# Linear attention and a routed feed-forward layer on 8 cores: gate rows of two experts from TensorE, the others by DMA; shorter routing; two more weight chunks split ahead

## The chip, the cores and the metric

The kernel runs on the 8 cores of one Trainium2 chip, all with the same program: each pair of cores holds one sequence of 1024 tokens, and each core computes the output of 512 of them. Nothing is exchanged between cores. The metric is the device time of the slowest core in microseconds (us), the median of several executions. A profile is one further execution; its span runs from the first to the last instruction of the slowest core, and the TensorE clock that the chip granted is given with it (1.00 is full speed, 2.4 GHz).

## The reference, cut to what matters

```python
x = x + attention(layernorm(x))          # q softmax over the head, k softmax over the sequence
x = x + ffn(layernorm(x))

def ffn(h):                              # h: [tokens, 256]
    scores = sigmoid(h @ gate_w.T)       # 16 experts in 4 groups of 4
    sc = scores + bias_e
    # group score: sum of the two largest of its four; keep the 2 best groups
    # (others set to 0), then the 4 best experts of what is left
    w = scores[picked]; w = w / (w.sum() + 1e-20) * 2.5
    routed = sum over experts e of  w_e * (relu(h @ up_e.T) ** 2) @ down_e.T
    shared = (relu(h @ shared_up.T) ** 2) @ shared_down.T    # 512 hidden units
    return routed + shared
```

All 16 experts are computed for all tokens, with weight 0 where an expert was not picked. Inputs and outputs are float32.

## The kernel before, in words

A core has 8 tiles of 128 tokens, 4 of them its own. The attention part (normalisation, keys, queries, state, output projection, residual x1) fills the first 50 us of the profile; the feed-forward part follows.

**Feed-forward part.** Hidden units are worked in 20 chunks of 128: chunks 0 to 3 are the shared units (SHARED = 4), chunk 4 + e is expert e. For chunk j, `up(j)` is 6 matmuls of 128x512 on TensorE (PE): the product of weights and tokens with each operand split into a high and a low float32r part, three passes over two halves of the channels. `down(j)` is 6 more, accumulating over all chunks into banks 5 and 6. PE's order is written out by hand: the first three chunks by halves of the tokens, then `up` up to chunk 6, `down(0)`, `g_turn`, `down(1)`, `up(7)`, `down(2)`, `down(3)`, and then `up(s)` and `down(s - 4)` in turn from s = 8.

**Between up and down.** For a shared chunk ScalarE (ACT) does relu into `u`, squares it into a bank of y, and copies it rounded to float32r into `y_hi` (`relu`, `square`, lines L617, L627, L631). For an expert VectorE (DVE) does both steps of `weigh(j)`: `u` = relu(hidden) times the expert's gate row (L933), then relu(hidden) times `u` into the y bank (L937, which raises `rooted`); ACT only copies to `y_hi` (L631). DVE makes the rest `y_lo` (`y_low(j)`, L944). DVE's order is `weigh(j)`, then `y_low(j - 1)`. The hidden bank of chunk j is used again by chunk j + 4, so `up(8)` waits for `rooted` of chunk 4, the first expert.

**Gate rows.** A gate row holds expert e's weight for each of the 512 tokens, in all 128 partitions. Routing (`route_scores`, `route_group`, `route_pick` on DVE, L872 to L918, 64 elements per partition in most of its operations) ends with `r_root` and raises `weight_done`. PE transposes it to 16x512 (`g_turn`, L450), ACT copies that to `g_chan` (`g_out`, L644) and issues from its own queue a DMA to `g_dram` in HBM (L647). SyncE (SP) waits for that DMA and reads the rows back, each broadcast to 128 partitions, in five loads (`G_LOADS`, L252): expert 0, experts 1 to 3, 4 to 7, 8 to 11, 12 to 15, into two buffers of four rows (`xn` and `e_tok`, free by then).

**Weights.** SP loads the chunks' weights two at a time (`f_load`, L241, 512 KB) into 4 slots of `raw_f`; ACT splits off the high part of a chunk (`f_split_hi`, L600), GpSimd (POOL) the low part (`f_split_lo`, L1036). `f_load(n)` for n of 4 and more waits until the low parts of both chunks of load n - 4 are made:

```python
def f_load(load):
    if load >= SLOTS:
        for j in range((load - SLOTS) * PER_LOAD, (load - SLOTS + 1) * PER_LOAD):
            sp.wait_ge(*f_lo_done(j))
```

So `f_load(8)` waits for the low parts of chunks 8 and 9, `f_load(9)` for those of chunks 10 and 11. ACT makes the high parts of chunks 0 to 5 before the feed-forward part, and that of chunk j + 6 (AHEAD = 6) behind `square(j)`.

**What sets the order around the change.** Each engine runs its instructions in the order of the program, and an engine that waits holds up everything behind it; this is so for SP too, which only waits and issues DMAs. SP's order is `f_load` 0 to 7, the gate loads 0 to 2, `f_load` 8 and 9, the gate loads 3 and 4, and the output.

Of the kernel before, what the change touches and what calls it, by code (L numbers as in the profile page):

```python
# [21 lines left out]
P = 128  # L22
# [17 lines left out]
G_LOADS = ((0, 1), (1, 4), (4, 8), (8, 12), (12, 16))  # L40


def layer_kernel(nc, x, weights, rows, columns, masks, out):
# [16 lines left out]
    with ExitStack() as ctx:  # L60
# [47 lines left out]
        r_half = sb("r_half", [P, 2, OWN * EG, 2])  # L108
        r_pair = sb("r_pair", [P, OWN * EG, 3])
# [6 lines left out]
        r_root = sb("r_root", [P, 1, OWN, E])  # L116
# [69 lines left out]
        gT_full, gT_out, g_saved = sem("gT_full"), sem("gT_out"), sem("g_saved")  # L186
        g_spread = [sem(f"g_spread{k}") for k in range(len(G_LOADS))]
# [32 lines left out]
        def _(sp):  # L220
# [48 lines left out]
        def _(pe):  # L269
# [175 lines left out]
            def g_turn():  # L445
                pe.wait_ge(weight_done, 1)

                pe.wait_ge(*hid_read(HID_BANKS.index(GATE_BANK)))
                for t in range(OWN):
                    mm = pe.transpose(bank[0:E, GATE_BANK, t * P:(t + 1) * P], r_root[:, 0, t, :], ident)  # L450
                mm.then_inc(gT_full, 1)

# [21 lines left out]
            def up(j):  # L474
# [5 lines left out]
                if HID_BANKS[j % len(HID_BANKS)] == GATE_BANK:  # L480

                    pe.wait_ge(gate_exp, 1)
                    if j >= len(HID_BANKS):
                        pe.wait_ge(gT_out, 1)
# [75 lines left out]
        def _(act):  # L560
# [112 lines left out]
            f_split_hi(0)  # L673
            k_exponent(0)
# [10 lines left out]
            f_split_hi(1)  # L685
            f_split_hi(2)
# [4 lines left out]
            f_split_hi(3)  # L691
# [4 lines left out]
            f_split_hi(4)  # L696
            ln_root("o1")
            f_split_hi(5)
# [9 lines left out]
            for j in range(CH):  # L708
# [4 lines left out]
                if j + AHEAD < CH:  # L713
                    f_split_hi(j + AHEAD)
                if j == 2:
                    g_out()

        @block.vector
        def _(dve):
# [158 lines left out]
            def route_group():  # L878

                by_group = r_list[:, :, 0:E].rearrange("p t (g e) -> p t g e", e=EG)  # L880
                pairs = r_half[:].rearrange("p h (t g) e -> p h t g e", g=EG)

                v.tensor_tensor(pairs[:, 0], by_group[:, :, :, 0::2], by_group[:, :, :, 1::2], ALU.max)
                then(v.tensor_tensor(pairs[:, 1], by_group[:, :, :, 0::2], by_group[:, :, :, 1::2], ALU.min))
                v.tensor_tensor(r_pair[:, :, 0:2], r_half[:, 0], r_half[:, 1], ALU.add)
                then(v.tensor_tensor(r_pair[:, :, 2], r_half[:, 0, :, 0], r_half[:, 0, :, 1], ALU.add))
# [17 lines left out]
            def route_pick():  # L904
# [13 lines left out]
                v.scalar_tensor_tensor(out=r_root[:, 0], in0=r_root[:, 0], scalar=ROUTED_SCALE,  # L918
# [205 lines left out]
```

## Time and profile before

| What | Value |
| --- | --- |
| Median of 3 runs (lowest, highest) | 124.39 us (123.68, 124.61) |
| The profiled execution's own time | 124.18 us |
| Its span on the slowest core (core 5) | 122.4 us |
| Spans of the 8 cores | 116.3 to 122.4 us |
| Busy: PE, DVE, ACT, POOL | 104.3, 83.6, 50.7, 37.1 us |
| Mean granted clock of the 8 cores | 0.944 to 0.971 |

The 1.8 us between the execution's own time and its span lie before the first and behind the last instruction. Busy times are sums over the whole span, and they hide where an engine waits: PE is busy 85% of the span. The profiled core is the slowest one, and where the cores differ is read from the same views of the other cores.

### The profile page before, as it was taken

Reading aid. Unit: us, or ns where it says so; the run is one execution under the profiler, and the core shown is the slowest. Engines: PE = TensorE matmul, PEld = TensorE weight load, DVE = VectorE, ACT = ScalarE, POOL = GpSimd, SP = SyncE. Lnnn points to the kernel's source line nnn. Section 1 sums busy time; section 2 is a strip of 40 time slices with the busy share of each in tenths; the row PEclk is TensorE's granted clock in tenths of the full one; section 3 lists DMA queues with packets and bytes.
Section 4 is the critical chain, followed back from the end, with each engine's and each line's share of the span. In section 5 each row is a group of like instructions: output and inputs, shape, how many; then the busy total and the mean of one; then the engine's idle time right before and its main releaser. Section 6 shows DMA issues by size and latency. Waiting matters only on the chain.

```text
span 122.4 us, 1650 instructions; the slowest of 8 cores (116.3 to 122.4 us)
## 1 busy us (share of the span) xinstructions
PE 104.3 (85%) x566; PEld 87.9 (72%) x566; DVE 83.6 (68%) x204; ACT 50.7 (41%) x104; POOL 37.1 (30%) x35
## 2 busy tenths in 40 slices
PE   6912999979999799699999990199999999999990
PEld 6901679869996598599976770178888888888860
DVE  0827969996994789952899220489999776677621
ACT  4115637096363244255892830155564441111100
POOL 0004090713994144000062440047576540000000
PEclk9998559999999999999999999559999999999999
DMA  3799994000005310500004219982936200000004
GB/s 130 111 289 179 328 336 181 8 0 0 0 0 174 107 70 0 171 0 0 0 0 98 90 14 96 383 344 50 356 137 244 99 0 0 0 0 0 0 0 171
DMA packets 4071, 12.74 MB, mean 104 GB/s; under 512 B 592, under 2 KB 720, under 8 KB 3680
## 3 DMA queue, kind: packets, MB, share of 16 engines
q1 hardware_dynamic: 4032, 12.62, 34.2%
q8 instruction: 4, 0.07, 0.2%
q10 hardware_dynamic: 32, 0.03, 0.1%
q14 instruction: 3, 0.02, 0.1%
HBM read 12.09 MB, written 0.56 MB: 103 GB/s over the span
## 4 chain that ended last, share of the span: by engine, by line
PE 57%; DVE 20%; DMA 12%; ACT 5%; issue 2%; SPq 1%; DVEq 0%; ACTq 0%
PE bank L502 18%; PE bank L458 17%; PE bank L362 6%; DMA raw_k<-weights 5%; DMA xn<-g_dram 5%; PE bank L291 4%; PE bank L281 2%; PE bank L354 2%; DVE root L746 2%; PE bank L432 2%; DVE x_tok L846 1%; DMA g_dram<-raw_k 1%; ACT e_chan L584 1%; DVE x_tok L1023 1%; PE bank L273 1%
## 5 line engine op out<-in xcount | busy, mean ns | idle before, releaser
L1036 POOL TENSOR_TENSOR w_lo<-raw_f,w_hi 128x512 fp32r<-128x512 f32 x20 | 26.2, 1311 | 44.5 <-ACT w_hi L600 44.5
L631 ACT ACTIVATE xT_hi<-bank 128x512 fp32r<-128x512 f32 x20 | 12.0, 599 | 28.5 <-DVE bank L937 28.4
L458 PE MATMUL bank<-f_hi,w_hi 128*128 128x512 f32 (+1 forms) x46 | 13.8, 382 | 5.6 <-DVE bank L937 5.5
L944 DVE TENSOR_TENSOR xT_lo<-bank,xT_hi 128x512 fp32r<-128x512 f32 x20 | 13.5, 681 | 2.8 <-ACT xT_hi L631 2.8
L458 PEld LDWEIGHTS bank<-f_hi,w_hi 128*128 128x128 f32 x46 | 8.1, 194 | 7.6 <-issue 6.6
L458 PE MATMUL bank<-f_hi,w_lo 128*128 128x512 f32 (+1 forms) x46 | 13.4, 372 | 0.0
L458 PE MATMUL bank<-f_lo,w_hi 128*128 128x512 f32 (+1 forms) x46 | 13.3, 372 | 0.0
L502 PE MATMUL bank<-xT_hi,w_hi 128*128 128x512 f32 x40 | 13.0, 404 | 0.0
L502 PE MATMUL bank<-xT_lo,w_hi 128*128 128x512 f32 x40 | 12.6, 392 | 0.1
L502 PE MATMUL bank<-xT_hi,w_lo 128*128 128x512 f32 x40 | 12.6, 392 | 0.0
L600 ACT ACTIVATE w_hi<-raw_f 128x512 fp32r<-128x512 f32 x20 | 12.3, 622 | 0.0
L933 DVE SCALAR_TENSOR_TENSOR e_chan<-bank,xn 128x512 f32<-128x512 f32 x8 | 5.5, 689 | 9.1 <-DMA xn<-g_dram 6.9
L937 DVE SCALAR_TENSOR_TENSOR bank<-bank,e_chan 128x512 f32<-128x512 f32 x16 | 11.2, 699 | 0.5
L273 PE MATMUL bank<-ones_c 128*128 128x128 f32 x60 | 8.8, 313 | 1.1 <-DVE eps_c L948 1.1
L458 PEld LDWEIGHTS bank<-f_hi,w_lo 128*128 128x128 f32 x46 | 8.5, 195 | 1.5
L458 PEld LDWEIGHTS bank<-f_lo,w_hi 128*128 128x128 f32 x46 | 8.5, 195 | 1.5
L273 PEld LDWEIGHTS bank<-ones_c 128*128 128x128 f32 x60 | 8.5, 227 | 1.1 <-DVE eps_c L948 1.1
L502 PEld LDWEIGHTS bank<-xT_hi,w_lo 128*128 128x128 f32 x40 | 7.7, 193 | 1.7
L502 PEld LDWEIGHTS bank<-xT_lo,w_hi 128*128 128x128 f32 x40 | 7.4, 188 | 2.1 <-DVE xT_lo L944 0.5
L502 PEld LDWEIGHTS bank<-xT_hi,w_hi 128*128 128x128 f32 x40 | 7.7, 195 | 1.6
L362 PE MATMUL bank<-e_tok,xn 128*128 128x128 f32 x64 | 7.6, 275 | 0.0
L281 PE MATMUL bank<-mask_c,xn 128*128 128x128 f32 x16 | 3.3, 342 | 4.9 <-ACT xn L572 2.7
(140 smaller groups left out, 171.8 us busy)
## 6 DMA issues: line engine op xcount, KB each, us to landing
raw_f<-weights SPq DMA_DIRECT2D x10, 512.0 KB, 6.2
e_tok<-g_dram SPq DMA_DIRECT2D x2, 1024.0 KB, 7.6
x_tok<-x SPq DMA_DIRECT2D x4, 256.0 KB, 5.1
xn<-g_dram SPq DMA_DIRECT2D x1, 1024.0 KB, 6.0
xn<-g_dram SPq DMA_DIRECT2D x1, 768.0 KB, 8.5
out<-x_tok SPq DMA_DIRECT2D x2, 256.0 KB, 2.1
row_c<-rows SPq DMA_DIRECT2D x1, 392.0 KB, 8.0
raw_k<-weights SPq DMA_DIRECT2D x1, 256.0 KB, 6.7
```

The costliest lines, as they stand in the source:

```text
L273: pe.matmul(bank[:, at, 0:P], ones_c[:], ones_c[:], start=True, stop=True)
L281: mm = pe.transpose(bank[:, XT_BANK[h][c], t * P:(t + 1) * P], xn[:, h * OWN + t, c * P:(c + 1) * P], ident)
L291: mm = pe.matmul(bank[:, K_BANK[h][c], :], w[:, at:at + P], a[:, k, h * TOK:(h + 1) * TOK], start=first, stop=last)
L362: mm = pe.matmul(bank[:, XE_BANK[c][k], c * P:(c + 1) * P], xn[:, t, k * P:(k + 1) * P], e_tok[:, t, c * P:(c + 1) * P], start=t == 0, sto ...
L458: mm = pe.matmul(bank[:, HID_BANKS[j % len(HID_BANKS)], tokens], w[:, at:at + P], a[:, k, tokens], start=n == 0, stop=n == 3 * KC - 1)
L502: mm = pe.matmul(bank[:, DOWN_BANKS[c], :], w[:, col:col + P], part[:, j % HB, :], start=j == 0 and n == 0, stop=j == CH - 1 and n == 2)
L600: a.activation(w_hi[:, f_columns(j)], f_raw(j), ACT.Copy).then_inc(f_w_hi, 1)
L631: a.activation(y_hi[:, j % HB, :], y, ACT.Copy).then_inc(y_hi_done, 1)
L933: v.scalar_tensor_tensor(out=u[:, j % HB, :], in0=hid, scalar=0.0, in1=g_of(e), op0=ALU.max, op1=ALU.mult).then_inc(weighed, 1)
L937: v.scalar_tensor_tensor(out=bank[:, Y_BANKS[j % YR], :], in0=hid, scalar=0.0, in1=u[:, j % HB, :], op0=ALU.max, op1=ALU.mult).then_inc(ro ...
L944: v.tensor_tensor(y_lo[:, j % HB, :], bank[:, Y_BANKS[j % YR], :], y_hi[:, j % HB, :].bitcast(F32), ALU.subtract).then_inc(y_lo_done, 1)
L1036: g.tensor_tensor(w_lo[:, f_columns(j)], f_raw(j), w_hi[:, f_columns(j)].bitcast(F32), ALU.subtract).then_inc(f_w_lo, 1)
```

## The change

Three things are changed.

**Gate rows.** PE makes the gate rows of experts 0 and 1 itself: `g_rows(e)` multiplies the column e of `r_root`, broadcast to 128 columns, with the identity, 4 matmuls of 128x128 into bank 6 (e = 0) or 5 (e = 1), and ACT copies the bank to the expert's row (`g_rows_copy`). The transposed gates use bank 5 in place of 7. `G_LOADS` becomes experts 2 and 3, 4 to 7, 8 to 11, 12 to 15. The DMA to `g_dram` moves from ACT's queue to SP's, and on SP `f_load(8)` and `f_load(9)` move ahead of it.

**Routing.** The sums of pairs in a group are made directly (six of them, three operations) in place of minima and maxima and three sums (four operations); picking and multiplying by the score is one operation in place of two; the added 1e-20 is a seventeenth element of the sum in place of an operation.

**Order.** ACT splits chunks 1 and 2 right behind chunk 0, and later chunks two further ahead in its list, so that chunks 6 and 7 are split before the feed-forward part and nothing is split behind `square(0)` and `square(1)`; POOL makes the low parts of chunks 1 and 2 between its softmax operations. PE does `gate(0)` ahead of the first products; `g_turn` and `g_rows` stand among `up(3)` to `up(6)`, ahead of `down(0)`, which now waits for both copies of the rows.

```diff
-G_LOADS = ((0, 1), (1, 4), (4, 8), (8, 12), (12, 16))
+PE_SPREAD = 2
+G_LOADS = ((PE_SPREAD, 4), (4, 8), (8, 12), (12, 16))
+G_BANK, SPREAD_BANK = 5, (6, 5)
...
-            for load in range(8):
+            for load in range(10):
                 f_load(load)
-            for n in range(3):
+            sp.wait_ge(gT_out, 1)
+            sp.dma_start(g_dram, g_chan).then_inc(g_saved, 16)
+            for n in range(len(G_LOADS)):
                 g_load(n)
-            f_load(8)
-            f_load(9)
-            g_load(3)
-            g_load(4)
...
+            def g_rows(e):
+
+                if SPREAD_BANK[e] == G_BANK:
+                    pe.wait_ge(gT_out, 1)
+                for t in range(OWN):
+                    mm = pe.matmul(bank[:, SPREAD_BANK[e], t * P:(t + 1) * P],
+                                   r_root[:, t, e:e + 1].broadcast_to([P, P]), ident, start=True, stop=True)
+                mm.then_inc(g_rows_full, 1)
...
             def down(j):
                 if j == 0:
 
-                    pe.wait_ge(x1T_out, KC)
+                    pe.wait_ge(g_rows_out, PE_SPREAD)
...
             warm(6, GATE_BANK)
-            up_by_half(0, range(EARLY - 1))
+            gate(0)
+            up_by_half(0, range(1))
             f_turn(1)
-            up_by_half(0, range(EARLY - 1, EARLY))
-            for h in range(2):
-                gate(h)
+            up_by_half(0, range(1, EARLY))
+            gate(1)
             up_by_half(1, range(EARLY))
 
-            for j in range(EARLY, 2 * SHARED - 1):
-                up(j)
+            up(EARLY)
+            up(EARLY + 1)
+            g_turn()
+            g_rows(0)
+            up(EARLY + 2)
+            g_rows(1)
+            up(EARLY + 3)
             down(0)
-            g_turn()
             down(1)
...
-                a.activation(g_chan, bank[0:E, GATE_BANK, :], ACT.Copy).then_inc(gT_out, 1)
-
-                act.wait_ge(gT_out, 1)
-                act.dma_start(g_dram, g_chan).then_inc(g_saved, 16)
+                a.activation(g_chan, bank[0:E, G_BANK, :], ACT.Copy).then_inc(gT_out, 1)
+
+            def g_rows_copy(e):
+                act.wait_ge(g_rows_full, e + 1)
+                a.activation(g_of(e), bank[:, SPREAD_BANK[e], :], ACT.Copy).then_inc(g_rows_out, 1)
...
                 square(j)
-                if j + AHEAD < CH:
-                    f_split_hi(j + AHEAD)
                 if j == 2:
                     g_out()
+                    g_rows_copy(0)
+                if j == 3:
+                    g_rows_copy(1)
+                if 2 <= j < CH - AHEAD:
+                    f_split_hi(j + AHEAD)
...
-                then(v.tensor_scalar(r_pick[:], r_left[:, :, 0:E], -NONE, None, ALU.is_equal))
-                then(v.tensor_tensor(r_root[:, 0], r_score[:], r_pick[:], ALU.mult))
-                then(v.tensor_reduce(r_sum[:, 0, :], r_root[:, 0], AX.X, ALU.add))
-                then(v.tensor_scalar(r_sum[:, 0, :], r_sum[:, 0, :], 1e-20, None, ALU.add))
+                picked = r_root[:, :, 0:E]
+                then(v.scalar_tensor_tensor(out=picked, in0=r_left[:, :, 0:E], scalar=-NONE, in1=r_score[:],
+                                            op0=ALU.is_equal, op1=ALU.mult))
+
+                then(v.tensor_reduce(r_sum[:, 0, :], r_root[:], AX.X, ALU.add))
                 then(v.reciprocal(r_sum[:, 1, :], r_sum[:, 0, :]))
...
             for j in range(2):
                 pool.wait_ge(q_top_done, j + 1)
                 g.tensor_tensor(heads(j), heads(j), of_heads(q_top, j), ALU.subtract).then_inc(q_less, 1)
+                if j == 0:
+                    pool.wait_ge(k_shift, KC)
+                f_split_lo(j + 1)
```

On SP, the rows from the fifth weight load to the gate loads stood like this before. `raw_f<-weights` is a load of two chunks, `xn<-g_dram` and `e_tok<-g_dram` are gate loads:

```order
L241 DMA raw_f<-weights 128x1024 [waits f_w_lo] x4
L252 DMA xn<-g_dram 128x512 [waits g_saved]
L252 DMA xn<-g_dram 128x1536
L252 DMA e_tok<-g_dram 128x2048
L241 DMA raw_f<-weights 128x1024 [waits f_w_lo] x2
L252 DMA xn<-g_dram 128x2048 [waits weighed]
L252 DMA e_tok<-g_dram 128x2048 [waits weighed]
```

The same place of SP now, with the store of the gates to HBM (`g_dram<-raw_k`) in it:

```order
L243 DMA raw_f<-weights 128x1024 [waits f_w_lo] x6
L260 DMA g_dram<-raw_k 16x512 [waits gT_out]
L254 DMA xn<-g_dram 128x1024 [waits g_saved]
L254 DMA e_tok<-g_dram 128x2048
L254 DMA xn<-g_dram 128x2048 [waits weighed]
L254 DMA e_tok<-g_dram 128x2048 [waits weighed]
```

All six waiting weight loads stand ahead of the store now, and the store ahead of every gate load; before, the last two weight loads stood behind the first three gate loads, and the store was ACT's.

On ACT, from `square(0)` (`bank<-e_chan`, then `xT_hi<-bank`) to the gates (`raw_k<-bank`), before:

```order
L627 ACTIVATE bank<-e_chan 128x512 [waits relu_done]
L631 ACTIVATE xT_hi<-bank 128x512 [waits squared]
L600 ACTIVATE w_hi<-raw_f 128x512 [waits f_in3]
L617 ACTIVATE e_chan<-bank 128x512 [waits hid_full] x2
L627 ACTIVATE bank<-e_chan 128x512 [waits y_lo_done,relu_done]
L631 ACTIVATE xT_hi<-bank 128x512 [waits squared]
L600 ACTIVATE w_hi<-raw_f 128x512 [waits f_in0]
L644 ACTIVATE raw_k<-bank 16x512 [waits gT_full]
L647 DMA g_dram<-raw_k 16x512 [waits gT_out]
```

And now, from `square(1)` on; `xn<-bank` is the copy of a gate row that PE made:

```order
L638 ACTIVATE bank<-e_chan 128x512 [waits relu_done]
L642 ACTIVATE xT_hi<-bank 128x512 [waits squared]
L628 ACTIVATE e_chan<-bank 128x512 [waits hid_full] x2
L638 ACTIVATE bank<-e_chan 128x512 [waits y_lo_done,relu_done]
L642 ACTIVATE xT_hi<-bank 128x512 [waits squared]
L655 ACTIVATE raw_k<-bank 16x512 [waits gT_full]
L659 ACTIVATE xn<-bank 128x512 [waits g_rows_full]
L611 ACTIVATE w_hi<-raw_f 128x512 [waits f_in0]
```

The split (`w_hi<-raw_f`) behind `square(1)` is gone, that behind `square(2)` stands behind the gates and the first row, and no DMA is issued by ACT.

On PE, from the last shared wait of `up(6)` to the transposes of the gates (`mask_c,r_root`, 16x128), before:

```order
L458 MATMUL bank<-f_hi,w_hi 128x512 [waits relu_done,f_w_lo,f_w_hi]
L458 MATMUL bank<-f_hi,w_hi 128x512
L458 MATMUL bank<-f_hi,w_lo 128x512 x2
L458 MATMUL bank<-f_lo,w_hi 128x512 x2
L502 MATMUL bank<-xT_hi,w_hi 128x512 [waits y_hi_done,x1T_out]
L502 MATMUL bank<-xT_hi,w_hi 128x512
L502 MATMUL bank<-xT_hi,w_lo 128x512 x2
L502 MATMUL bank<-xT_lo,w_hi 128x512 [waits y_lo_done]
L502 MATMUL bank<-xT_lo,w_hi 128x512
L450 MATMUL bank<-mask_c,r_root 16x128 [waits relu_done,weight_done]
```

And now, from the end of `up(4)` to the start of `up(6)`, where `mask_c,r_root` with 128x128 are the gate rows:

```order
L467 MATMUL bank<-f_lo,w_hi 128x512 x2
L450 MATMUL bank<-mask_c,r_root 16x128 [waits x1T_out,weight_done]
L450 MATMUL bank<-mask_c,r_root 16x128 x3
L458 MATMUL bank<-mask_c,r_root 128x128 x4
L467 MATMUL bank<-f_hi,w_hi 128x512 [waits relu_done,f_w_lo,f_w_hi]
L467 MATMUL bank<-f_hi,w_hi 128x512
L467 MATMUL bank<-f_hi,w_lo 128x512 x2
L467 MATMUL bank<-f_lo,w_hi 128x512 x2
L458 MATMUL bank<-mask_c,r_root 128x128 [waits gT_out]
L458 MATMUL bank<-mask_c,r_root 128x128 x3
L467 MATMUL bank<-f_hi,w_hi 128x512 [waits relu_done,f_w_lo,f_w_hi]
```

`g_turn` stood behind three more pieces of work (`up(5)`, `up(6)`, `down(0)`) than now, and 8 matmuls of 128x128 are new.

## Rows read from the trace of the kernel before

**Rows 1.** The chain that ended last, from routing's end: start us, us, what
```profile
66.18 0.61 DVE xT_lo L944
...
69.12 1.70 DMA g_dram<-raw_k
...
70.84 6.59 DMA xn<-g_dram
...
79.13 2.90 PE bank L458 x6
...
83.84 1.36 PE bank L458 x6
...
86.56 1.36 PE bank L458 x6
```
**Rows 2.** Stages: us, busy PE PEld DVE ACT POOL, PEclk, DMA share, GB/s
```profile
48.70:50.10 1.40, 0.00 (x0) 0.00 (x0) 1.30 (x7) 0.05 (x1) 0.00 (x0) 1.00 0.31 38
...
73.00:76.00 3.00, 0.59 (x3) 0.17 (x1) 0.00 (x0) 0.00 (x0) 0.00 (x0) 1.00 0.93 83
76.00:83.00 7.00, 3.87 (x10) 3.09 (x11) 4.44 (x7) 2.23 (x4) 1.75 (x2) 0.51 0.90 336
```
**Rows 3.** Timeline of DVE in routing: start us, us, line, what, idle before
```profile
58.42 0.23 DVE L872 TENSOR_TENSOR r_pick<-r_exp 128x64 f32<-128x64 f32 x1 [1.53 <-ACT r_exp L639]
...
59.75 0.19 DVE L883 TENSOR_TENSOR r_half<-r_list 128x32 f32<-128x32 f32 x1
...
60.40 0.20 DVE L888 TENSOR_REDUCE r_group<-r_pair 128x16 f32<-128x48 f32 x1
...
61.61 1.14 DVE L901 SCALAR_TENSOR_TENSOR r_list<-r_group,r_list 128x64 f32<-128x64 f32 x1
...
64.09 0.90 DVE L913 TENSOR_SCALAR r_pick<-r_left 128x64 f32<-128x64 f32 x1
```
**Rows 4.** Timeline of POOL in the same stretch
```profile
61.37 1.29 POOL L1036 TENSOR_TENSOR w_lo<-raw_f,w_hi 128x512 fp32r<-128x512 f32 x1 [12.69 <-ACT w_hi L600]
63.64 1.29 POOL L1036 TENSOR_TENSOR w_lo<-raw_f,w_hi 128x512 fp32r<-128x512 f32 x1 [0.98 <-ACT w_hi L600]
```
**Rows 5.** Timeline of PE: transposes of 128x128, and the start of up(5)
```profile
50.12 1.09 PE L442 MATMUL bank<-mask_c,x_tok 128*128 128x128 f32 x8 [1.44 <-DVE x_tok L846]
...
62.90 0.61 PE L458 MATMUL bank<-f_hi,w_hi 128*128 128x512 f32 x2
```
**Rows 6.** Timeline of ACT: square, copy, split and gates one behind the other
```profile
66.87 0.60 ACT L627 ACTIVATE bank<-e_chan 128x512 f32<-128x512 f32 x1 [2.33 <-DVE xT_lo L944]
67.50 0.60 ACT L631 ACTIVATE xT_hi<-bank 128x512 fp32r<-128x512 f32 x1
68.00 0.62 ACT L600 ACTIVATE w_hi<-raw_f 128x512 fp32r<-128x512 f32 x1
68.52 0.57 ACT L644 ACTIVATE raw_k<-bank 16x512 f32<-16x512 f32 x1
```
**Rows 7.** Timeline of DVE: the two steps of one expert
```profile
81.82 0.68 DVE L933 SCALAR_TENSOR_TENSOR e_chan<-bank,xn 128x512 f32<-128x512 f32 x1
82.53 0.70 DVE L937 SCALAR_TENSOR_TENSOR bank<-bank,e_chan 128x512 f32<-128x512 f32 x1
```
**Rows 8.** DMA issues in short windows (64:66, 72:74, 91:95, page): KB, us to landing
```profile
raw_f<-weights SPq DMA_DIRECT2D x1, 512.0 KB, 3.8
...
raw_f<-weights SPq DMA_DIRECT2D x1, 512.0 KB, 11.0
...
e_tok<-g_dram SPq DMA_DIRECT2D x1, 1024.0 KB, 4.5
...
xn<-g_dram SPq DMA_DIRECT2D x1, 768.0 KB, 8.5
...
xn<-g_dram SPq DMA_DIRECT2D x1, 256.0 KB, 6.6
```
**Rows 9.** The first gate load on core 2, the fastest core
```profile
xn<-g_dram SPq DMA_DIRECT2D x1, 256.0 KB, 3.7
```

More of the change, by code:

```diff
@@ L107, in layer_kernel @@
         r_pick = sb("r_pick", [P, OWN, E])
-        r_half = sb("r_half", [P, 2, OWN * EG, 2])
-        r_pair = sb("r_pair", [P, OWN * EG, 3])
+        r_pair = sb("r_pair", [P, OWN * EG, 6])
         r_group = sb("r_group", [P, 2, OWN, EG])
@@ L115, in layer_kernel @@
         r_sum = sb("r_sum", [P, 2, OWN])
-        r_root = sb("r_root", [P, 1, OWN, E])
+        r_root = sb("r_root", [P, OWN, E + 1])
         r_exp = sb("r_exp", [P, OWN, 2, E])
@@ L186, in layer_kernel @@
         gT_full, gT_out, g_saved = sem("gT_full"), sem("gT_out"), sem("g_saved")
+        g_rows_full, g_rows_out = sem("g_rows_full"), sem("g_rows_out")
         g_spread = [sem(f"g_spread{k}") for k in range(len(G_LOADS))]
@@ L446, in g_turn @@
                 pe.wait_ge(weight_done, 1)
-                pe.wait_ge(*hid_read(HID_BANKS.index(GATE_BANK)))
+                pe.wait_ge(x1T_out, KC)
                 for t in range(OWN):
-                    mm = pe.transpose(bank[0:E, GATE_BANK, t * P:(t + 1) * P], r_root[:, 0, t, :], ident)
+                    mm = pe.transpose(bank[0:E, G_BANK, t * P:(t + 1) * P], r_root[:, t, 0:E], ident)
                 mm.then_inc(gT_full, 1)
+            def g_rows(e):
[5 more added lines that the diff above has]
+                mm.then_inc(g_rows_full, 1)
             def up_product(j, tokens):
@@ L482, in up @@
                     pe.wait_ge(gate_exp, 1)
-                    if j >= len(HID_BANKS):
-                        pe.wait_ge(gT_out, 1)
                 up_product(j, slice(0, TOK)).then_inc(hid_full, 1)
@@ L673, in _ @@
             f_split_hi(0)
+            f_split_hi(1)
+            f_split_hi(2)
             k_exponent(0)
@@ L684, in _ @@
             xe_copy(0)
-            f_split_hi(1)
-            f_split_hi(2)
+            f_split_hi(3)
+            f_split_hi(4)
             for c in range(KC):
@@ L690, in _ @@
             xe_copy(1)
-            f_split_hi(3)
+            f_split_hi(5)
             for c in range(KC):
@@ L695, in _ @@
             ln_root("o0")
-            f_split_hi(4)
+            f_split_hi(6)
             ln_root("o1")
-            f_split_hi(5)
+            f_split_hi(7)
             ln_root("f0")
@@ L880, in route_group @@
                 by_group = r_list[:, :, 0:E].rearrange("p t (g e) -> p t g e", e=EG)
[L881 to L886, printed above, removed]
+                scores = r_list[:, :, 0:E].rearrange("p t (g e) -> p t g e", e=EG)
+                pairs = r_pair[:].rearrange("p (t g) n -> p t g n", g=EG)
+                v.tensor_tensor(pairs[:, :, :, 0:3], scores[:, :, :, 0:3], scores[:, :, :, 1:4], ALU.add)
+                v.tensor_tensor(pairs[:, :, :, 3:5], scores[:, :, :, 0:2], scores[:, :, :, 2:4], ALU.add)
+                then(v.tensor_tensor(pairs[:, :, :, 5:6], scores[:, :, :, 0:1], scores[:, :, :, 3:4], ALU.add))
                 best = r_group[:, 0]
@@ L912, in route_pick @@
                 then(last)
-                then(v.tensor_scalar(r_pick[:], r_left[:, :, 0:E], -NONE, None, ALU.is_equal))
-                then(v.tensor_tensor(r_root[:, 0], r_score[:], r_pick[:], ALU.mult))
-                then(v.tensor_reduce(r_sum[:, 0, :], r_root[:, 0], AX.X, ALU.add))
-                then(v.tensor_scalar(r_sum[:, 0, :], r_sum[:, 0, :], 1e-20, None, ALU.add))
+                picked = r_root[:, :, 0:E]
+                then(v.scalar_tensor_tensor(out=picked, in0=r_left[:, :, 0:E], scalar=-NONE, in1=r_score[:],
+                                            op0=ALU.is_equal, op1=ALU.mult))
+                then(v.tensor_reduce(r_sum[:, 0, :], r_root[:], AX.X, ALU.add))
                 then(v.reciprocal(r_sum[:, 1, :], r_sum[:, 0, :]))
-                v.scalar_tensor_tensor(out=r_root[:, 0], in0=r_root[:, 0], scalar=ROUTED_SCALE,
+                v.scalar_tensor_tensor(out=picked, in0=picked, scalar=ROUTED_SCALE,
                                        in1=r_sum[:, 1, :].unsqueeze(2).broadcast_to([P, OWN, E]),
@@ L928, in weigh @@
                     dve.wait_ge(squared, j - HB + 1)
+                if e < PE_SPREAD:
+                    dve.wait_ge(g_rows_out, e + 1)
                 for n, (lo, _) in enumerate(G_LOADS):
@@ L949, in _ @@
             v.memset(r_list[:, :, E:E + 4], NONE)
+            v.memset(r_root[:, :, E:E + 1], 1e-20)
             x_stats("x0")
@@ L1067, in _ @@
                 g.tensor_tensor(heads(j), heads(j), of_heads(q_sum[:, 1, :], j), ALU.mult).then_inc(q_soft, 1)
-            for j in range(1, CH):
+            for j in range(3, CH):
                 f_split_lo(j)
```

## The prediction

> **What bounds the kernel now.** I read the spans of the cores, then the chain that ended last, then the stages of the place where that chain leaves PE, then the timelines of the five engines and the DMA issues there. From about 50 us on the chain is PE, except for one stretch: from the end of routing on DVE it runs over ACT, the store of the gates to HBM (1.70 us), the first gate load (6.59 us) and the first expert's two steps on DVE, and returns to PE at 79.13 [rows 1]. PE had run out of work at 73.6 and stood idle for 5.5 us; the stage from 73 to 76 shows PE busy for 0.59 of 3 us while the DMA engines are 93% busy and yet move only 83 GB/s, and in the stage from 76 to 83 the granted clock is 0.51 of full, mostly the lower level of 1.2 GHz [rows 2]. So the 12 matmuls from 79.13 to 83.84 took 4.71 us in place of 2 x 1.36: the stall costs 5.5 us of idleness and 2.0 us of clock. Behind it PE is the bound: 2.72 us per expert, against DVE's three operations of about 0.7 us [rows 1, 7].
>
> What the change is worth is read from this place: when does the last thing that PE needs arrive, and which thing is it.
>
> **Part 1, routing and splits.** Two DVE operations of 64 elements took 1.14 us (L901) and 0.90 us (L913), where L872 of the same size took 0.23 [rows 3]; each ended just as a split on POOL did (62.66 and 64.93 [rows 4]). In the changed kernel chunks 6 and 7 are split before, and chunk 8 not before `square(2)`, which needs routing to be over, so POOL is idle during routing. L901 gives back 0.9 us. L913 becomes one operation with its successor, which gives 0.9 too (0.90 and 0.25 for 0.22). The addition of 1e-20 goes with its wait: 0.2, as L872 by size of step. The sums of pairs took 0.65 us from 59.75 to 60.40; three operations with one wait in place of four with two, and twice the elements to reduce, leave a gain of 0.2 (bounds 0 and 0.3). Against it, `gate(0)` moves ahead of one half product on PE, which pushes the second turn of tokens back: 8 small matmuls at 1.09 us at most [rows 5] less a half product at 0.68 is 0.4 at most; part of it meets a wait, and I take 0.15. The splits of chunks 1 and 2 fall into idle times of ACT and POOL ahead of the softmax; if that cover were gone, each would cost its 0.5 us on ACT. `weight_done` comes at 66.17 - 2.2 + 0.15 = 64.1.
>
> **Part 2, the rows from PE.** `up(4)` ends at 62.9 [rows 5], or 63.05 with the shift, and PE then waits 1.05 us for routing. Transposes and four products of 128x128 take some 1.0 us (eight of that size: 1.09 [rows 5]), and `up(5)` runs to 66.5. ACT does `square(2)` from 64.8 (0.7 behind routing's end, as before), then by the steps of [rows 6]: copy 65.4, gates 65.9, row 0 66.5, split of chunk 8 67.0, `square(3)` 67.5, copy 68.1, row 1 at 68.6, done 69.2. PE does row 1 at 66.5, `up(6)` to 68.3, and waits 0.9 us for that copy before `down(0)`. The new PE work is 8 small matmuls, 1.0 us, all in this stretch. A broadcast column as weights is shown by no row; below it costs what a transpose costs, above twice as much, 0.5 us more for each row, of which the wait for ACT hides most. DVE makes `y_low(3)` at 68.7 and the experts 0 and 1 from 69.3 to 72.1 [rows 7]. So the old stall is gone: PE goes on from 69.2 through eight products of 1.36 us to 80.1, and two thirds into `down(5)`, at 81.0, it meets the next one.
>
> **Part 3, the new place of the stall.** `down(5)` ends with `y_low(5)`, which stands on DVE behind expert 2, and expert 2 needs the first gate load. On SP that load stands behind the store, and the store behind `f_load(9)`, which waits until POOL has made the low part of chunk 11. ACT splits chunk 11 behind `square(5)`, which waits for expert 1 on DVE. So the gates, ready on ACT at 66.5, are sent only after: expert 1 done 72.1; copy 72.1 and split 72.65 to 73.25; POOL 1.29 us to 74.6 [rows 4, 6]; `f_load(9)` issued 74.7, store 75.1. Before, the store left at 69.12.
>
> The store now goes through SP's queue right behind 512 KB. Bounds: 1.7 us, as it took with nothing in flight [rows 1], and 3.8 us, the landing time of a weight load on its own [rows 8], counted from that load's issue. That a later transfer waits for the earlier ones of its queue is shown by `f_load(8)` behind the gate loads, 11.0 us [rows 8], so I take the latter: landed 78.5 (with the former 76.8). The Trainium skill ("DMA: Bandwidth & Descriptors", Queues, rings and completion order) says that on each DMA engine the descriptors of one queue are consumed in ring order, while different queues take turns: by that, leaving ACT's queue costs the store its own turn, and the sum would be 1.7 us less without it.
>
> The first gate load is now 512 KB. No row shows this size. From below: 3.7 us for the first load on core 2 [rows 9] and 4.5 for 1024 KB on its own; from above 6.6 for 256 KB and 8.5 for 768 KB in the first batch [rows 8]. The slowest core counts, its own first load is the nearest row, and the 83 GB/s of [rows 2] speak for a slow first load; with fewer transfers queued behind I take 6.0. Issued 78.6, landed 84.6; expert 2's two steps to 86.1, `y_low(5)` to 86.7, PE resumes at 86.75, after 5.7 us of idleness.
>
> **The sum.** Before, the same two matmuls of `down(5)` began at 86.56 - 0.45 = 86.1 [rows 1], with 2.0 us of clock loss in that. After: 86.75, and the clock falls again after so long an idle stretch, 2.0 us more, paid behind it. Difference +2.65 us. What follows (PE-bound to the end; the gate rows of experts 4 to 7 lie right behind in the queue, 1024 KB at the 336 GB/s of [rows 2], and are needed some 3 us after the first) is unchanged. 124.18 + 2.6 = 126.8 us for the profiled execution, 0.2 below the median shown, so 126.8 stands. About 1% is what a measurement here can tell from no change.
>
> **Rivals.**
> Gate load quick, clock lost (result: no change). If the 512 KB land in 3.7 to 4.5 us, PE resumes 1.5 to 2.3 us earlier: 124.5 to 125.3. For it: core 2, and 1024 KB in 4.5. Against: the 6.6 of the slowest core. It decides below a landing time of 4.8 us.
> Gate load quick and clock kept (faster). At 3.7 us PE is idle for 3.4 us only; if the clock does not fall, another 2.0 us are saved: 122.5. For it: in a wait of 1.44 us before 50.12 the clock stayed at 1.00 [rows 2, 5]. Against: 3.4 us is more than twice that, and behind 5.5 us the clock fell [rows 2].
> The Trainium skill (the same page, Anatomy of one DMA) fits a transfer, for GpSimd's path, as 2.0 us plus bytes over 436 GB/s; an estimate from it is 3.2 us for 512 KB and 124.0 us for the kernel, 122.0 with the clock kept. This case's traces do not agree: 6.6 us for 256 KB, where it gives 2.6.
> Gate load as slow as in the first batch before (8.5 us, the 768 KB): 129.3. Against: nothing else is in the queue.
> The change does what it seems to be for. If the gates left SP early, PE would not stop at 81.0 in place of 86.1: 119.1. Against: the program's order on SP, ACT and POOL allows no other sequence; only if the shape of one of these waits is misread.
>
> **How the numbers follow.** Forecast 0.53 (its own range 125.7 to 128.4: store 1 us earlier, load 6.6 and 0.9 us more of clock); quick load with clock lost 0.24; with clock kept 0.13, the page's rule in it; slow load 0.06; no stall 0.04. Faster by over 1%: 0.13 + 0.04 = 0.17. Within 1%, up to 125.6: 0.24. Slower: 0.59. The range goes from 122.8, inside the third case, to 128.8, and leaves out the fast end of that case, the slow load and the case without a stall, 0.17 in all.
>
> **What would show it.** Right: L901 and its successor of L913 at 0.2 us; no wait for a DMA at the first expert; PE idle about 1 us before the transposes, 0.9 before `down(0)`, and 5 to 6 us inside `down(5)` with DVE's wait for `xn<-g_dram` beside it; `f_load(9)` issued around 74.7 and the store right behind it; a clock near 0.5 for some us after. Wrong: the store issued before the low part of chunk 11 is made, a first gate load under 4.8 us, or a clock of 1.00 throughout.

## The result, and the profile after

The change makes the kernel slower: the changed kernel takes 1.034 of the time before (95% interval 1.025 to 1.044), which is 128.7 us against 124.4 us. The profiled execution took 129.01 us, with a span of 127.2 us on core 5, where before it was 122.4 us on the same core. Three of the changed kernel's five executions had some cores of one die at a lower clock than the others and took 135.8 to 136.9 us; such executions are left out of every ratio here, which leaves 128.14 and 129.01 us for the changed kernel.

The chain that ended last, from the last operation of routing on (start us, us, what), stands against [rows 1]:

```profile
64.13 0.23 DVE r_root L936
...
64.41 0.60 PE bank L450 x4
65.01 0.89 PE bank L458 x8
...
67.29 0.89 PE bank L458 x8
...
69.57 1.50 PE bank L509 x6
...
72.35 1.29 POOL w_lo L1057
...
73.71 1.30 POOL w_lo L1057
...
75.45 3.63 DMA g_dram<-raw_k
79.09 7.24 DMA xn<-g_dram
...
86.45 0.70 DVE e_chan L953
...
88.52 1.22 PE bank L509 x2
89.74 2.56 PE bank L467 x6
92.30 1.80 PE bank L509 x6
```

It no longer leaves PE for the first gate row: the two rows are PE's own (L458). It leaves PE behind `down(0)` (69.57), and runs over ACT's copy and split, two splits on POOL, the store and the first gate load, and returns at 88.52. The stages of the same core (us, then busy PE, PEld, DVE, ACT, POOL, then granted clock, DMA share, GB/s), against [rows 2]:

```profile
76.00:81.00 5.00, 5.00 (x24) 4.14 (x23) 0.00 (x0) 0.00 (x0) 0.00 (x0) 1.00 0.36 111
81.00:88.50 7.50, 0.48 (x3) 0.06 (x1) 2.01 (x4) 0.59 (x2) 0.00 (x0) 0.85 0.94 210
88.50:94.10 5.60, 5.58 (x15) 4.43 (x16) 5.50 (x9) 3.19 (x7) 3.71 (x3) 0.59 0.50 192
94.10:100.00 5.90, 5.90 (x28) 4.89 (x27) 5.65 (x10) 3.24 (x7) 4.02 (x4) 1.00 0.39 133
```

The old stall is gone and a longer one stands 8 us later: PE has nothing to do from 81.5 to 88.5, and then works at 0.59 of the clock until 94.1. The four engines' timelines say who waits for whom (idle time before, and what ended it, in brackets). DVE:

```profile
58.79 0.23 DVE L889 TENSOR_TENSOR r_pick<-r_exp 128x64 f32<-128x64 f32 x1 [1.53 <-ACT r_exp L650]
...
61.84 0.22 DVE L918 SCALAR_TENSOR_TENSOR r_list<-r_group,r_list 128x64 f32<-128x64 f32 x1
...
63.40 0.23 DVE L931 SCALAR_TENSOR_TENSOR r_root<-r_left,r_score 128x64 f32<-128x64 f32 x1
...
86.45 0.69 DVE L953 SCALAR_TENSOR_TENSOR e_chan<-bank,xn 128x512 f32<-128x512 f32 x1 [13.63 <-DMA xn<-g_dram]
```

POOL, then PE, then ACT, then SP's queue:

```profile
67.82 1.29 POOL L1057 TENSOR_TENSOR w_lo<-raw_f,w_hi 128x512 fp32r<-128x512 f32 x1 [18.98 <-ACT w_hi L611]
...
72.35 2.65 POOL L1057 TENSOR_TENSOR w_lo<-raw_f,w_hi 128x512 fp32r<-128x512 f32 x2 [1.12 <-ACT w_hi L611]
```
```profile
64.41 0.60 PE L450 MATMUL bank<-mask_c,r_root 128*16 128x128 f32 x4 [0.96 <-DVE r_root L936]
...
88.52 0.79 PE L509 MATMUL bank<-xT_lo,w_hi 128*128 128x512 f32 x1 [7.04 <-DVE xT_lo L964]
```
```profile
71.15 0.60 ACT L642 ACTIVATE xT_hi<-bank 128x512 fp32r<-128x512 f32 x1 [1.29 <-PE bank L509]
```
```profile
71.31 4.09 SPq L243 DMA_DIRECT2D raw_f<-weights  x2
75.45 0.42 SPq L260 DMA_DIRECT2D g_dram<-raw_k  x1
79.09 0.34 SPq L254 DMA_DIRECT2D xn<-g_dram  x1
```

Routing's two slow operations went from 1.14 and 0.90 us [rows 3] to 0.22 and 0.23, since POOL, which worked beside them before [rows 4], had been idle for 18.98 us when it began at 67.82. The gate rows' store, issued at 69.12 before, is issued at 75.45, behind `f_load(9)`; the first gate load at 79.09 instead of 70.84.

### The profile page after: what moved, and what is told of

Read it like the earlier page. It is cut to its first block, busy times and chain, and to the rows that moved or that the text cites. A ratio compares the mean times of both kernels' runs of the same rounds, so it can differ in the third digit from the quotient of the medians.

```text
span 127.2 us, 1682 instructions; the slowest of 8 cores (121.5 to 127.2 us)
## 1 busy us (share of the span) xinstructions
PE 106.3 (84%) x582; PEld 89.9 (71%) x582; DVE 81.6 (64%) x202; ACT 51.5 (40%) x106; POOL 37.0 (29%) x35
## 4 chain that ended last, share of the span: by engine, by line
PE 55%; DVE 18%; DMA 14%; ACT 5%; issue 3%; POOL 2%; SPq 1%; DVEq 0%; ACTq 0%
PE bank L509 17%; PE bank L467 16%; DMA xn<-g_dram 6%; DMA raw_k<-weights 6%; PE bank L362 5%; PE bank L291 4%; DMA g_dram<-raw_k 3%; POOL w_lo L1057 2%; PE bank L281 2%; PE bank L432 2%; PE bank L354 2%; DVE root L763 1%; PE bank L458 1%; DVE x_tok L863 1%; ACT e_chan L595 1%
## 5 line engine op out<-in xcount | busy, mean ns | idle before, releaser
L509 PE MATMUL bank<-xT_lo,w_hi 128*128 128x512 f32 x40 | 13.1, 406 | 7.0 <-DVE xT_lo L964 7.0
```

The source lines that it names most:

```text
L509: mm = pe.matmul(bank[:, DOWN_BANKS[c], :], w[:, col:col + P], part[:, j % HB, :], start=j == 0 and n == 0, stop=j == CH - 1 and n == 2)
```

## The experiments

**1. Is it the place of the gates in SP's order?** Two kernels. In the changed kernel the store and the first gate loads go ahead of weight loads 8 and 9:

```
 e1_gates_ahead, against the changed kernel
-            for load in range(10):
+            for load in range(8):
                 f_load(load)
             sp.wait_ge(gT_out, 1)
             sp.dma_start(g_dram, g_chan).then_inc(g_saved, 16)
-            for n in range(len(G_LOADS)):
-                g_load(n)
+            g_load(0)
+            g_load(1)
+            f_load(8)
+            f_load(9)
+            g_load(2)
+            g_load(3)
```

> The changed kernel with SP's old order put back: the store of the gates and the gate loads of experts 2 to 7 stand ahead of the weight loads 8 and 9. Theory (the gates are sent late because the store stands behind weight load 9): the store is issued at about 66.8 us in place of 75.4, the first gate load lands near 76, PE does not wait in down(5) (7.0 us) and the clock stays at 1.00 (2.4 us): about 119.3 us, 0.96 of the kernel before. Rival (the row of TensorE products, their copies or another wait sets the time anyway): 124 us or more.

Measured: 119.38 us, ratio to the kernel before 0.964 (0.960 to 0.968). On its slowest core (core 1, span 117.8) SP's queue and the first wait on DVE read:

```profile
66.77 0.34 SPq L260 DMA_DIRECT2D g_dram<-raw_k  x1
68.40 0.34 SPq L254 DMA_DIRECT2D xn<-g_dram  x1
```
```profile
75.51 0.69 DVE L957 SCALAR_TENSOR_TENSOR e_chan<-bank,xn 128x512 f32<-128x512 f32 x1 [2.69 <-DMA xn<-g_dram]
```

The gate load still takes 7.0 us there, but it is issued 10.7 us earlier than on the slowest core of the changed kernel, and the 2.69 us that DVE waits are covered by PE's work on hand: between 60 and 96 us PE's only wait, on every core, is that for routing, 0.98 us at most. Nothing but the order of SP's DMAs differs, and 3.4% slower has become 3.6% faster. So the slowdown comes from the order in which SP issues its DMAs, which is worth 7%, and not from the work that the change adds.

The other way round, the kernel before gets only one weight load ahead of its gate loads:

```
 e4_before_load8_ahead, against the kernel before
-            for load in range(8):
+            for load in range(9):
                 f_load(load)
...
                 g_load(n)
-            f_load(8)
             f_load(9)
```

> The kernel before with one edit: weight load 8 moved ahead of the gate loads on SP. Theory: SP waits for the low part of chunk 9 (72.7 us in place of 70.8) and the first gate load queues behind 512 KB: 4 us later, about 128 us, ratio 1.03. Rival (order on SP is hidden by the landing time of the first gate load): ratio 1.00 to 1.01.

Measured: 127.65 us, ratio 1.031 (1.024 to 1.039). Core 1, the slowest, by the chain and by PE's timeline:

```profile
71.97 0.33 SPq L241
72.34 8.11 DMA xn<-g_dram
```
```profile
82.15 1.19 PE L457 MATMUL bank<-f_hi,w_hi 128*128 128x512 f32 x2 [9.37 <-DVE bank L936]
```

Both kernels came out as the theory said: moving one weight load ahead makes the kernel before about as slow as the changed one, with PE idle for 9.37 us instead of 5.53.

**2. What the new stall consists of.** First the store, moved to ACT's queue in the changed kernel, where it was before:

```
 e2_store_on_act, against the changed kernel
                 f_load(load)
-            sp.wait_ge(gT_out, 1)
-            sp.dma_start(g_dram, g_chan).then_inc(g_saved, 16)
...
                 a.activation(g_chan, bank[0:E, G_BANK, :], ACT.Copy).then_inc(gT_out, 1)
+                act.wait_ge(gT_out, 1)
+                act.dma_start(g_dram, g_chan).then_inc(g_saved, 16)
```

> The changed kernel with the store alone back on ACT's queue; the gate loads stay behind weight loads 8 and 9 on SP. Theory (of the late arrival, 3.6 us are the store behind the weight load, and SP's wait for the low part of chunk 11 is the rest): the gate loads are issued at 75.5 in place of 79.1 and land up to 3.6 us earlier: 125.1 us, ratio 1.006 to the kernel before; 123 if the clock then stays up. Rival (the gate load then shares the engines with weight load 9 and lands as late as now): 128 us.

Measured: 127.86 us, ratio 1.033 (1.029 to 1.036), no different from the changed kernel's 1.034. The store leaves at 65.98 and lands in 1.6 us, and is out of the chain (core 4, the slowest):

```profile
74.82 0.33 SPq L243
75.20 10.50 DMA xn<-g_dram
```

Yet the gate load, now issued right behind `f_load(9)`, lands at 85.70, where it did at 86.33. From the issue of `f_load(9)` it is 10.9 us here and 11.3 (75.07 to 86.33) with the store in between. The weight load itself lands 6.7 us after its issue here, 3.8 us in the changed kernel: on the slowest core the two 512 KB loads took about 11 us together, one after the other or in flight at once. That is what the rival said, and the 125.1 us of the theory did not come.

The other cores say something else. From the issue of `f_load(9)` to the landing of the gate load the median of the eight cores is 9.7 us (8.3 to 11.3) in the changed kernel and 7.7 us (6.0 to 10.9) here, in one execution each. The prediction gave the store's turn in SP's queue a price of 1.7 us: the median shows about that, 2.0 us, and the slowest core shows 0.4. As the time is that of the slowest core, little of it is seen in the ratio.

Then the gate load. Its landing differs by core in one and the same execution (changed kernel, cores 0 to 7: 6.7, 5.1, 4.6, 6.5, 4.7, 7.2, 4.5, 6.7 us). Two kernels put another load of 512 KB in its place: one where each partition reads a row of its own, one where all partitions read one row of the static weights:

```
 e12_load_other_rows and e11_load_static_row, against the changed kernel
+                if n == 0:
+                    sp.dma_start(g_slots[0][:, 2:4, :].rearrange("p e n -> p (e n)"),
+                                 weights[:, 0:2 * TOK]).then_inc(g_spread[n], 16)
+                    return
 (in e11_load_static_row: weights[0:1, 0:2 * TOK].partition_broadcast(P))
```

> The changed kernel with the first gate load replaced by a load of 512 KB of weights, 4 KB for each partition from rows of their own, at the same place in the queue (so the gate weights of experts 2 and 3 are not the right ones in this run). It measures the landing time that I put at 6.0 us and that was 7.2. If the one row that is read for all 128 partitions (of HBM just written, or simply the same 4 KB for all) makes the load slow: landing after 3.8 us, PE idle 3.4 us less. If the queue, its start or the traffic of all cores does: 6 to 7 us as now.

> The changed kernel, with its first gate load (512 KB) replaced by one of the same size and form that hands one row of 4 KB of the static weights to all partitions; the gates of experts 2 and 3 are therefore left out of the computation. Theory (all partitions read the same 4 KB, and all eight cores do so): it lands like the gate load of the changed kernel, 4.5 to 7.2 us by core. Rival (it is the row just written to HBM that is slow to read back): it lands like the load with rows of its own or sooner, 3.8 to 6 us, and the slowest core under 6. Nothing else in the kernel moves; about 128 us by the theory, about 126.5 by the rival.

Measured: 127.58 and 128.27 us (one execution each). Landing, cores 0 to 7: 5.6, 4.0, 5.0, 3.9, 3.9, 6.3, 3.8, 6.7 us with rows of their own; 4.0, 6.2, 4.8, 4.4, 4.9, 5.4, 4.2, 4.8 us with one static row. With rows of their own the slowest core is at 6.7 us, PE idle for 6.93 us there, so the first expectation (3.8 us, PE idle 3.4 us less) is met on some cores and not on the one that counts. With one static row the slowest core is at 6.2 us and the time at 128.27, between theory and rival. The medians over the cores are 5.8 us in the changed kernel, 4.5 and 4.8 in these, so reading back what was just written may cost about 1 us, which one execution each does not show; and one row for all partitions shows no clear cost beside rows of their own (0.3 us of median). Neither explains the spread from about 4 to over 6 us between cores, which stays in all three.

What the record does show is a pattern by pairs. Of cores 0 and 1, 2 and 3, 4 and 5, 6 and 7, each pair working on one sequence, one is quick and one is slow: in the changed kernel 4.5 to 5.1 us and 6.5 to 7.2. The quick one is always the one that issues its load earlier, counted from its own first instruction (core 1 at 77.08, core 0 at 77.68; core 4 at 78.50, core 5 at 79.09). It is so in all four pairs of the changed kernel, of e1_gates_ahead, of e6_fill_stall below and of the two runs here, by 0.4 to 2.9 us. In the changed kernel the DMA engines of the four quick cores moved 215 to 239 GB/s while their gate load was in flight, those of the slow ones 119 to 131. By what mechanism the later core loses is not shown. Nor is what the gate load of 1024 KB costs that SP issues 0.38 us behind the first: core 5 moved 0.86 MB until its 512 KB had landed (7.24 us at 119 GB/s), so part of that load came along, and every run here has it there.

Last, the clock. The 24 added matmuls have zeros for weights and add nothing to the sums; they stand in `down(5)` ahead of its wait, to keep PE busy through the stall:

```
 e6_fill_stall, against the changed kernel
+                        if j == SHARED + 1:
+                            pe.wait_ge(zero_done, 1)
+                            for _ in range(24):
+                                pe.matmul(bank[:, DOWN_BANKS[0], :], zero_r[:], f_hi[:, 0, :], start=False, stop=False)
                         pe.wait_ge(y_lo_done, j + 1)
```

> The changed kernel with 24 matmuls of 128x512 with zeros as weights added inside down(5), just ahead of its wait for y_low(5); they add zero to the output bank and take some 5.4 us of the 7.0 us in which PE is idle there. Theory (the fall of the clock is the price of the idle stretch, 2.4 us beside it): the clock stays at 1.00 behind the stall and the time is 126.3 us, 2.4 less than the changed kernel, with the gate load landing as late. Rival (the clock falls for another reason, or PE resumes later by the added work): 128.5 us or more.

(`zero_r` is filled ahead of time by DVE and ACT.) Measured: 127.09 us, ratio 1.022 (1.014 to 1.030): 1.2% less than the changed kernel at face value, about half of the expected 2.4 us, and the two intervals overlap. The profiled execution was the longest of four, 128.80 us (the others 125.85 to 127.22). Its stages on core 3, the slowest (span 127.0), and on core 5 (span 123.6):

```profile
core 3: us, PE busy (x) PEld busy (x) DVE busy (x) ACT busy (x) POOL busy (x), PEclk, DMA share, GB/s
...
88.00:90.00 2.00, 1.20 (x4) 1.01 (x5) 1.97 (x5) 1.12 (x2) 0.62 (x1) 0.85 0.30 78
90.00:92.00 2.00, 2.00 (x6) 1.52 (x6) 1.97 (x5) 1.11 (x2) 1.37 (x2) 0.50 0.77 238
```
```profile
core 5: us, PE busy (x) PEld busy (x) DVE busy (x) ACT busy (x) POOL busy (x), PEclk, DMA share, GB/s
...
88.00:90.00 2.00, 2.00 (x10) 1.63 (x9) 1.95 (x4) 1.12 (x2) 1.38 (x2) 1.00 0.79 246
90.00:92.00 2.00, 2.00 (x11) 1.65 (x10) 1.97 (x4) 1.12 (x2) 1.26 (x2) 1.00 0.71 287
```

The fill ends at 86.8 on core 3, before the gates come, and PE is idle for another 1.96 us; in the second stage shown the clock is at its lower level (0.50). Cores 3 and 7 (1.79 us idle) lost the clock, the other six, idle for 1.47 us or less (four of them not at all), kept it at 1.00 after the stall. The same is seen without zeros: in e2_store_on_act core 0 was idle for 1.78 us in `down(5)`, and the clock was 0.50 from 83 to 85 us, soon after. So it is the idle time that costs the clock, and a filled wait keeps it; a wait that outlasts the fill by 1.8 us loses it again. This slowest core gains almost nothing (span 127.0 against 127.2). In two of the three shorter executions the slowest core had a mean clock of 0.972 and 0.973, where the changed kernel's slowest had 0.946 in both of its executions.

**3. What each part of the change is worth in the kernel before.** The gate rows on PE are left out in all three. The lists of splits alone:

```
 e5_before_splits_ahead, against the kernel before (ACT; POOL's low parts follow)
             f_split_hi(0)
+            f_split_hi(1)
+            f_split_hi(2)
... (3 to 7 follow, each two places earlier in the list)
-                if j + AHEAD < CH:
+                if 2 <= j < CH - AHEAD:
                     f_split_hi(j + AHEAD)
```

> The kernel before with the splits two chunks further ahead (ACT and POOL lists as in the changed kernel), routing and gates as before. Theory (two DVE operations of routing waited for POOL's splits): L901 and L913 take 0.22 us each in place of 1.14 and 0.90, routing ends 1.6 us earlier and so does the stall: 122.8 us, ratio 0.987. Rival (the two operations are slow of themselves, or the splits cost as much ahead): ratio 1.00 or above.

Measured: 123.24 us median (123.00 to 132.51) against 123.66, with no ratio that could be given: the time is inconclusive, 0.3% at face value. The trace is not. The same two operations as before, with nothing of them changed and POOL idle beside them (core 2):

```profile
61.34 0.23 DVE L903 SCALAR_TENSOR_TENSOR r_list<-r_group,r_list 128x64 f32<-128x64 f32 x1
...
62.91 0.20 DVE L915 TENSOR_SCALAR r_pick<-r_left 128x64 f32<-128x64 f32 x1
```

They took 1.14 and 0.90 us before [rows 3], so their slowness was the splits beside them, as the theory had it. Routing, from its first operation to `weight_done`, takes 6.1 us instead of 7.75 (58.42 to 66.17). The shorter routing alone:

```
 e7_before_routing_only, against the kernel before (the sums of pairs change too, as in the changed kernel)
...
-                then(v.tensor_scalar(r_pick[:], r_left[:, :, 0:E], -NONE, None, ALU.is_equal))
-                then(v.tensor_tensor(r_root[:, 0], r_score[:], r_pick[:], ALU.mult))
-                then(v.tensor_reduce(r_sum[:, 0, :], r_root[:, 0], AX.X, ALU.add))
-                then(v.tensor_scalar(r_sum[:, 0, :], r_sum[:, 0, :], 1e-20, None, ALU.add))
+                picked = r_root[:, :, 0:E]
+                then(v.scalar_tensor_tensor(out=picked, in0=r_left[:, :, 0:E], scalar=-NONE, in1=r_score[:],
+                                            op0=ALU.is_equal, op1=ALU.mult))
+                then(v.tensor_reduce(r_sum[:, 0, :], r_root[:], AX.X, ALU.add))
```

> The kernel before with the shorter routing alone: the merged equality test, the constant column in the sum and the direct pair sums; no gate rows on TensorE, the old lists of splits ahead, the old order of loads. Theory: the routing ends about 0.7 us earlier (its last operation was at about 64.7 us, it would be at about 64.0), the gate loads are issued that much earlier and all 0.7 us comes out of the wait of 5.5 us before expert 2, since nothing else stands between them: about 123.2 us against 123.9, ratio 0.994. Rival: the splits of chunks 8 and 9 are late on GpSimd and share its port with VectorE during the routing, so that an earlier end of the routing is given back: ratio 1.000. Together with the kernel that has both (0.9894) and the one that has the splits alone, it says whether the two add up.

Measured: ratio 1.001 (0.996 to 1.006). The groups of DVE in routing (busy us, mean ns), and POOL's timeline:

```profile
L900 DVE SCALAR_TENSOR_TENSOR r_list<-r_group,r_list 128x64 f32<-128x64 f32 x1 | 1.3, 1285 | 0.0
L913 DVE SCALAR_TENSOR_TENSOR r_root<-r_left,r_score 128x64 f32<-128x64 f32 x1 | 0.9, 921 | 0.0
```
```profile
61.32 1.30 POOL L1037 TENSOR_TENSOR w_lo<-raw_f,w_hi 128x512 fp32r<-128x512 f32 x1 [12.69 <-ACT w_hi L599]
63.59 1.28 POOL L1037 TENSOR_TENSOR w_lo<-raw_f,w_hi 128x512 fp32r<-128x512 f32 x1 [0.98 <-ACT w_hi L599]
```

The merged operation takes 921 ns where it takes 0.23 us in the changed kernel: it runs from 64.04 and ends with the split on POOL, as its predecessor did. Merging two operations does not shorten a wait for the other engine's operation. Routing ended 0.48 us earlier (65.69 against 66.17), less than the 0.7 expected, and the ratio of 0.994 expected lies outside the interval: the rival's 1.000 is what came. The Trainium skill ("GPSIMD Engine Reference", Specifications) says that GpSimd shares its SBUF interfaces with VectorE, with contention for VectorE's instructions with two SBUF inputs and those in a two-port mode. The trace agrees in that L900 with its two inputs takes 1285 ns beside a split and 0.22 us (as L918) without.

Both together:

> The kernel before with the splits two chunks ahead and the shorter routing, gates and SP's order as before, no rows from TensorE. Theory (these parts bring the gates 2.2 to 2.6 us earlier, and the rows from TensorE are worth the rest of the gain of e1_gates_ahead): 122 us, ratio 0.98, with PE still idle for 3 to 4 us before up(8) and the clock falling. Rival (the rows from TensorE bring nothing once routing is short): 119.5 us, as e1_gates_ahead.

Measured: 122.79 us, ratio 0.989 (0.985 to 0.993), a gain, but less than the 0.98 expected. Each part alone shows 0.3% or nothing, both show 1.1%. In the traces the two simply add: routing takes 7.75 us before, 6.1 with the splits ahead, 7.3 with the shorter routing, 5.6 with both. Routing ended at about 63.2 and PE's wait before `up(8)`, 5.53 us before, was (core 5)

```profile
76.55 1.19 PE L457 MATMUL bank<-f_hi,w_hi 128*128 128x512 f32 x2 [4.33 <-DVE bank L939]
```

The step from 0.989 to the 0.964 of e1_gates_ahead is what the gate rows from PE add, together with the new order of PE that goes with them, which no run takes apart: with them the stall is not made shorter but taken away.

**4. The best version.** From e1_gates_ahead, PE's transposes stand one chunk later, so that PE does not wait for routing (0.96 us before 64.41 in the changed kernel):

```
 e9_turn_later, against e1_gates_ahead
             up(EARLY + 1)
+            up(EARLY + 2)
             g_turn()
             g_rows(0)
-            up(EARLY + 2)
-            g_rows(1)
             up(EARLY + 3)
+            g_rows(1)
+            up(2 * SHARED - 1)
             down(0)
             down(1)
-            up(2 * SHARED - 1)
```

> e1_gates_ahead with one more edit on PE: the transposes of the gates stand behind up(5) in place of up(4), and up(7) ahead of down(0). Theory (PE's waits of 1.0 us for routing and 0.4 us for the copy of row 1 are filled, and the gate load has 2 us to spare): 118.0 us, ratio 0.952. Rival (the gates go later and the slack on the slowest core is gone, so that PE stops in down(5)): 119.4 us or more.

Measured: 118.29 us, ratio 0.955 (0.952 to 0.957), faster than both kernels and near the 118.0 expected. From 60 us to 96 us PE has no wait on any core, and the chain is PE without a gap (core 7, the slowest, span 116.5):

```profile
62.88 1.59 PE bank L471 x7
64.47 0.44 PE bank L454 x4
64.91 0.89 PE bank L462 x8
65.80 1.39 PE bank L471 x6
67.19 0.89 PE bank L462 x8
```

## Why the prediction was right, and where its sizes were off

The sign, the mechanism and the place were right. The time, 128.7 us, lies only just inside the range, which ends at 128.8, and beyond the 128.4 that the forecast gave itself; the profiled 129.01 us is 2.2 us above the 126.8 forecast. The misses in size all point the same way, so that the range held is in part luck. By its own steps:

- **Part 1, routing.** Predicted 64.1 for `weight_done`, measured 64.36. L901's successor 0.22 us, the merged operation 0.23, POOL idle: as written. Routing became 2.18 us shorter for the 2.2 predicted; the difference is the shift of its start, taken as 0.15 us and measured at 0.37 (58.79 against 58.42). The reason given, that POOL's splits made these operations slow, is shown by e5_before_splits_ahead, which moves nothing but splits, and by e7_before_routing_only, which keeps them and keeps 1285 and 921 ns.
- **Part 2, the rows from PE.** This step mis-sized the work on PE. Each row is 8 instructions in 0.89 us, above a transpose's price and inside the upper bound, so that the new work was 1.78 us instead of the 1.0 of the sum. The wait for ACT hid the rest, as the bound supposed: `down(0)` starts at 69.41 against 69.2, without the 0.9 us of waiting that the prediction named as a sign. The work took the wait's place.
- **Part 3, the queue.** The chain through ACT, POOL and `f_load(9)` was the one named. POOL finished chunk 11's low part at 75.0 against 74.6: ACT's copies for chunks 4 and 5 waited for PE (1.29 us for `down(0)`, 0.24 for the next product), a wait that the prediction did not have, and chunks 10 and 11 came to POOL back to back (2.65 us). The store and the gate load were issued at 75.45 and 79.09 against 75.1 and 78.6.
- **Part 3, the landing.** This is the term that was too small: 6.0 us taken, 7.24 measured on the slowest core. The argument "fewer transfers queued behind" had no row to bear it: the nearest row gave 6.59 for half the size. The estimate by the Trainium skill, 3.2 us for 512 KB ("DMA: Bandwidth & Descriptors", Anatomy of one DMA, a fit for GpSimd's path), was lower still. This trace does not agree: the gate load took 4.5 us on the quickest core of the changed kernel.
- **The sum.** PE resumed at 88.52 against 86.75, 1.77 us late: 0.5 from the issue, 1.24 from the landing. The 14 matmuls to 94.10 took 5.58 us for 3.17 (seven thirds of 1.36), so the clock cost 2.4 us against 2.0. Together 2.65 + 1.77 + 0.4 = 4.8 us, the difference of the two spans.
- **The rivals.** The quick gate load did happen, on three of the eight cores (4.6, 4.7 and 4.5 us on cores 2, 4 and 6), and the slowest core's 7.2 us sets the time. On those three PE was idle for 4.09 to 4.49 us and the clock still fell (0.50, 0.64 and 0.67 from 84 to 88), so that of the two quick rivals the one with the clock lost was seen, and the one with the clock kept on no core. Its condition, a clock kept over 3.4 us of idleness, fails by far: the clock fell after 1.78 us (e2_store_on_act) and 1.79 us (e6_fill_stall), and a look at core 2 of the kernel before would have told (PE idle for 2.55 us, then 0.50 from 73.2 to 75.0). The slow load (8.5 us, 129.3 us for the kernel), given 0.06, came nearer than its chance says: 7.24 us lies midway between it and the 6.0 taken, and the time is nearer to 129.3 than to 126.8. What spoke against it, that nothing else is in the queue, was not so: the load of 1024 KB was issued at 79.47, right behind. "No stall" needed another order on SP; e1_gates_ahead shows what it is worth: 119.4 us, against 119.1 worked out for it.

## What to carry to other kernels

An issuing queue is an engine too: when a step is moved past a queued transfer, ask what that transfer waits for, and follow it back over all engines. Here the gates, ready at 66.7, waited 8.7 us for a buffer of weights needed much later; put first what is ready first. A shorter chain of small operations gains little while another engine holds them up: of the 2.2 us that routing lost, 1.6 came from moving POOL's splits away. One and the same work came out at 0.964 or at 1.034 by the order of a few DMAs. And for a transfer on the critical path take the slowest core's time for the nearest size, not less than the smaller one took, and look at all cores before giving a price: a step can be worth 2 us on the middle core and 0.4 on the one that counts.

## What the hardware showed that was not expected

The same load of 512 KB, at the same place of the same program, landed in 4.5 us on one core and 7.2 us on another. Of the two cores of a pair (0 and 1, 2 and 3, and so on) the one that issued it later was the slow one, in each of the 20 pairs looked at in five kernels. On the slowest core two such loads took about 11 us together, behind each other or at once. A float32 product of 128x128 by 128x128 on PE is two instructions and 0.22 us, and four transposes are four instructions. And of the cores in one execution of e6_fill_stall, core 5 kept its clock at 1.00 behind 1.47 us of idle time, while core 3 was at 0.50, that is 1.2 GHz, behind 1.96 us: the loss is paid after the wait, not in it.
